# Graph layers in a software pipeline: one product with the wide scale on GpSimd instead of VectorE, and a new order of all engines

### What is the reference?

```python
# layer 0: two 1-D convolutions (the second has 17 taps), a message product with exp(-dist) * adj, a GRU cell
# layer 1: out = gate * norm * (adj @ (x @ theta * norm)) + (1 - gate) * (x @ W_h), then elu
# layer 2: h = layer_norm(x); x + relu((adj @ h) @ W_rel + b_rel + h @ W_root)
# layer 3:
agg = epsilon * x + adjacency @ x
h = agg @ W1 + b1                         # 128 -> 512, four chunks of 128 ("hidden")
h = silu(h * rsqrt(mean(h * h) + eps) * w)  # the wide scale "rms_wide" is the rsqrt of it
out = h @ W2 + b2
```

### What was edited?

The hidden chunk 3 is multiplied with `rms_wide` by GpSimd, with a signal of its own (`scaled_3_ready`), and VectorE no longer does it. The order of operations within a turn is new on TensorE, ScalarE, VectorE, GpSimd and in the DMA queue; banks, lags and the waits that guard buffers are set anew for it. In the W2 product of the last layer, chunks 2 and 3 now have lag 7, in the turn behind chunk 0. Every matmul of before is still there, with the same shape. On GpSimd no other operation is new. The operations that read or write chunk 3, the loop's range and the DMA queue:

```diff
-FIRST_TURN, LAST_LAG = -1, 9
+FIRST_TURN, LAST_LAG = -1, 8
...
 # sync
+                g = t.back(7)
+                if g.real:
+                    sp.wait_ge(result_ready, g.upto())
+                    sp.dma_start(d_out[:, g.n, :, :], result[:, :, :]).then_inc(stored, 16)
+                g = t.back(2)
+                if g.real:
+                    if g.past(1): sp.wait_ge(rows_summed, g.upto(1))
+                    sp.dma_start(adj_rows[:, :, :], d_adj_rows[:, g.n, :, :]).then_inc(rows_loaded, 16)
...
                 g = t.back(1)
                 if g.real:
+                    if g.past(4): sp.wait_ge(conv_rel_done, g.steps(2, 2, 4))
+                    if g.past(4): sp.wait_ge(adj_eps_ready, g.upto(4))
                     sp.dma_start(adj[g % 4][:, :, :], d_adj[:, g.n, :, :]).then_inc(adj_loaded[g % 4], 16)
...
 # vector
-                g = t.back(6)
-                if g.real:
-                    dve.wait_ge(rms_wide_ready, g.upto())
-                    dve.tensor_tensor(hidden[3][:, :, :], hidden[3][:, :, :], rms_wide[:, :, :], ALU.mult)
...
+                g = t.back(7)
+                if g.real:
+                    dve.scalar_tensor_tensor(out=silu[3][:, :, :], in0=silu[3][:, :, :], scalar=1.0, in1=hidden[3][:, :, :],
+                                             op0=ALU.add, op1=ALU.mult).then_inc(silu_ready, 1)
...
 # gpsimd
+                g = t.back(6)
+                if g.real:
+                    pool.wait_ge(rms_wide_ready, g.upto())
+                    pool.tensor_tensor(hidden[3][:, :, :], hidden[3][:, :, :], rms_wide[:, :, :], ALU.mult).then_inc(scaled_3_ready, 1)
...
 # scalar
+                g = t.back(6)
+                if g.real:
+                    act.wait_ge(scaled_3_ready, g.upto())
+                    act.activation(silu[3][:, :, :], hidden[3][:, :, :], ACT.Tanh, scale=half_rms[:, 3:4])
```

More of the change, by code:

```diff
@@ new lines, in turn @@
+                g = t.back(7)
+                if g.real:
+                    pe.wait_ge(silu_ready, g.steps(2, 4))
+                    per_graph(bank[7], lambda b: silu[2][:, b, :], lambda b: weight("W2", P, 2 * P), start=False, stop=False)
+                g = t.back(4)
+                if g.real:
+                    pe.wait_ge(h1n_ready, g.upto())
+                    turned(bank[1], h1n).then_inc(h1_turned, 1)
+                g = t.back(6)
+                if g.real:
+                    pe.wait_ge(square_ready, g.upto())
+                    turned(bank[5], square).then_inc(square_turned, 1)
@@ new lines, in turn @@
+                if g.real:
+                    pe.wait_ge(silu_ready, g.steps(3, 4))
+                    per_graph(bank[7], lambda b: silu[3][:, b, :], lambda b: weight("W2", P, 3 * P), start=False, stop=True)
+                g = t.back(4)
+                if g.real:
+                    pe.wait_ge(h1_steps, g.steps(1, 2))
+                    per_graph(bank[3], lambda b: h1[:, b, :], lambda b: weight("W_t")).then_inc(gate_done, 1)
+                g = t.back(5)
+                if g.real:
+                    pe.wait_ge(even_from_odd_ready, g.upto(-2))
+                    pe.wait_ge(h2nn_ready, g.upto())
+                    turned(bank[0], h2nn).then_inc(h2_turned, 1)
@@ new lines, in turn @@
+                g = t.back(7)
+                if g.real:
+                    pe.wait_ge(silu_ready, g.steps(4, 4))
+                    per_graph(bank[7], lambda b: silu[1][:, b, :], lambda b: weight("W2", P, 1 * P), start=False, stop=False).then_inc(out_1_done, 1)
+                g = t.back(4)
+                if g.real:
+                    pe.wait_ge(h1_lo_ready, g.upto())
+                    two_products(bank[6], h1_hi, h1_lo, hom_het_hi, hom_het_lo, 0).then_inc(hom_het_done, 1)
+                    if g.past(2): pe.wait_ge(square_summed, g.upto(2))
+                    two_products(bank[5], h1_hi, h1_lo, hom_het_hi, hom_het_lo, 2).then_inc(hom_het_done, 1)
@@ L474, in turn @@
                     pe.wait_ge(rel_0_ready, g.upto())
+                    for b in range(0, 2):
+                        last = pe.matmul(bank[5][:, b % 2 * 2 + 1, :], adj[g % 4][:, b, :], rel[:, b, :],
+                                         start=False, stop=True, skip_group_check=True)
+                    last.then_inc(conv_rel_done, 1)
                     for b in range(2, 4):
@@ L478, in turn @@
                     last.then_inc(conv_rel_done, 1)
[L479 to L482, removed]
                 g = t.back(3)
                 if g.real:
-                    pe.wait_ge(nmp_lo_ready, g.upto())
-                    split_product(bank[4][:, :, :], "hh", 2 * P, h0_hi[g % 2][:, :, :], h0_lo[g % 2][:, :, :]).then_inc(n_hidden_done, 1)
+                    split_product(bank[6][:, :, :], "ih", 3 * P + 0 * P, nmp_hi[:, :, :], nmp_lo[:, :, :], start=False, stop=False)
                     pe.wait_ge(x_conv_lo_ready, g.upto())
-                    split_product(bank[2][:, :, :], "ih", 0 * P, x_conv_hi[:, :, :], x_conv_lo[:, :, :], start=False)
-                    split_product(bank[2][:, :, :], "ih", 3 * P + 0 * P, nmp_hi[:, :, :], nmp_lo[:, :, :], start=False, stop=False).then_inc(r_nmp_done, 1)
-                    split_product(bank[5][:, :, :], "ih", 3 * P + 2 * P, nmp_hi[:, :, :], nmp_lo[:, :, :], stop=False)
+                    split_product(bank[6][:, :, :], "ih", 0 * P, x_conv_hi[:, :, :], x_conv_lo[:, :, :], start=False).then_inc(r_done, 1)
                 g = t.back(6)
@@ L508, in turn @@
+                    odd_conv_taps(bank[2][:, :, 0:HALF + 2], range(6, 8))
+                    odd_conv_taps(bank[2][:, :, 0:HALF + 2], range(4, 6)).then_inc(odd_conv_2_done, 1)
+                    if g.first: pe.wait_ge(pool_setup, CONV2_READY)
+                    if g.past(1): pe.wait_ge(gate_steps, g.steps(2, 2, 1))
+                    even_conv_taps(by_parity(bank[0]), range(0, 3))
                 g = t.back(3)
                 if g.real:
-                    split_product(bank[2][:, :, :], "ih", 1 * P, x_conv_hi[:, :, :], x_conv_lo[:, :, :], start=False)
@@ L511, in turn @@
[L511 removed]
+                    pe.wait_ge(left_square_ready, g.upto(-1))
+                    pe.wait_ge(gru_steps, g.steps(2, 2))
+                    turned(bank[3], gru).then_inc(gru_turned, 1)
                 g = t.back(2)
                 if g.real:
[L514 to L515 removed]
@@ L516, in turn @@
-                    if g.first: pe.wait_ge(pool_setup, CONV2_READY)
-                    if g.past(3): pe.wait_ge(x3_half_ready, g.steps(2, 2, 3))
-                    even_conv_taps(by_parity(bank[3]), range(0, 3))
-                    even_conv_taps(by_parity(bank[3]), range(6, 9))
-                g = t.back(3)
+                    pe.wait_ge(left_square_ready, g.upto())
+                    per_graph(bank[6], lambda b: left[:, b, :], lambda b: right[:, b, :]).then_inc(dist_done, 1)
+                g = t.back(5)
@@ new lines, in turn @@
+                g = t.back(4)
+                if g.real:
+                    act.wait_ge(h1_turned, g.upto())
+                    act.activation(h1[:, :, :], bank[1][:, :, :], ACT.Relu).then_inc(h1_steps, 1)
+                    act.activation(h1_hi[:, :, :], bank[1][:, :, :], ACT.Relu).then_inc(h1_steps, 1)
+                g = t.back(6)
+                if g.real:
+                    act.wait_ge(square_turned, g.upto())
+                    for b in range(PER):
+                        last = act.activation(square[:, b, :], bank[5][:, b, :], ACT.Copy, accum_out=square_sum[:, b:b + 1])
+                    last.then_inc(square_summed, 1)
@@ new lines, in turn @@
+                g = t.back(3)
+                if g.real:
+                    act.wait_ge(n_hidden_done, g.upto())
+                    act.activation(hidden_n[:, :, :], bank[7][:, :, :], ACT.Identity, bias=half_hh_n[:, :], scale=0.5).then_inc(hidden_n_ready, 1)
+                    act.wait_ge(rows_loaded, g.transfers(1))
+                    for b in range(PER):
+                        last = act.activation(adj_rows[:, b, :], adj_rows[:, b, :], ACT.Copy, accum_out=row_sum[:, b:b + 1])
+                    last.then_inc(rows_summed, 1)
+                    act.wait_ge(r_done, g.upto())
+                    act.activation(candidate[:, :, :], bank[6][:, :, :], ACT.Tanh, bias=gate_bias[:, 0:1], scale=0.5).then_inc(gate_steps, 1)
@@ L720, in turn @@
-                if g.real:
-                    act.wait_ge(h1_turned, g.upto())
-                    act.activation(h1[:, :, :], bank[2][:, :, :], ACT.Relu).then_inc(h1_ready, 1)
-                    act.activation(h1_hi[:, :, :], bank[2][:, :, :], ACT.Relu).then_inc(h1_hi_ready, 1)
-                g = t.back(6)
-                if g.real:
-                    act.wait_ge(square_turned, g.upto())
-                    for b in range(PER):
-                        last = act.activation(square[:, b, :], bank[1][:, b, :], ACT.Copy, accum_out=square_sum[:, b:b + 1])
-                    last.then_inc(square_summed, 1)
@@ L769, in turn @@
```

(179 more changed lines are left out.)

707 lines of the change are left out of this document (296 added, 411 removed).

### Where does the old version spend its time?

The page is one execution under the profiler, slowest core; times in us unless marked ns, Lnnn a source line. Parts: engine busy times, 40 slices in busy tenths (PEclk is TensorE's granted clock), DMA queues, the critical chain, the costliest instruction groups (busy, mean ns, idle before and its releaser), DMA issues.

```text
span 1225.9 us, 23727 instructions
## 1 busy us (share of the span) xinstructions
PE 1177.7 (96%) x8412; PEld 1095.9 (89%) x8412; DVE 1076.2 (88%) x3107; ACT 871.5 (71%) x2022; POOL 719.8 (59%) x718
## 2 busy tenths in 40 slices
PE   2999999999999999999999999999999999999876
PEld 2899999999999999999999999999999999999765
DVE  3479999999999999999999999999999999989985
ACT  1556877777787777787777778777777877777764
POOL 4346655666665665666566666556666656656441
PEclk9999999999999999999999999999999999999988
DMA  4010011100111110111110011111011111000000
GB/s 158 10 42 29 2 35 35 36 6 31 35 36 36 36 35 1 36 35 36 36 36 19 17 36 36 36 35 36 2 35 35 36 36 36 27 2 27 18 18 18
DMA packets 19270, 38.08 MB, mean 31 GB/s; under 512 B 2256, under 2 KB 2256, under 8 KB 19024
## 3 DMA queue, kind: packets, MB, share of 16 engines
q1 hardware_dynamic: 19152, 36.57, 9.1%
HBM read 28.18 MB, written 8.39 MB: 30 GB/s over the span
## 4 chain that ended last, share of the span: by engine, by line
PE 93%; DVE 4%; POOL 1%; DMA 1%; issue 1%; ACT 1%; SPq 0%; DVEq 0%; POOLq 0%
PE bank L355 23%; PE bank L372 20%; PE bank L373 20%; PE bank L374 20%; PE bank L361 6%; PE bank L476 1%; PE bank L366 1%; PE bank L480 1%; DMA rows<-in_rows_dram 1%; DVE h2nn L1096 1%; DVE hom L882 0%; POOL silu L1147 0%; DVE norm_stats L937 0%; DVE silu L1004 0%; POOL norm_scale L1232 0%
## 5 line engine op out<-in xcount | busy, mean ns | idle before, releaser
L372 PE MATMUL bank<-c_hi,weights_hi 128*128 128x256 f32 (+1 forms) x544 | 156.8, 288 | 0.0
L373 PE MATMUL bank<-c_lo,weights_hi 128*128 128x256 f32 (+1 forms) x544 | 156.6, 288 | 0.0
L374 PE MATMUL bank<-c_hi,weights_lo 128*128 128x256 f32 (+1 forms) x544 | 156.5, 288 | 0.0
L355 PE MATMUL bank<-weights,silu 128*128 128x128 f32 x1024 | 134.5, 281 | 11.8 <-DVE silu L1004 11.8
L355 PEld LDWEIGHTS bank<-weights,silu 128*128 128x128 f32 x1024 | 126.2, 197 | 13.7 <-DVE silu L1004 13.1
L708 ACT ACTIVATE c<-bank,bn_bias,bn_scale 128x512 f32<-128x512 f32 x32 | 24.9, 778 | 136.4 <-PE bank L374 136.4
L1225 POOL TENSOR_SCALAR deg_scale<-row_sum 128x4 f32<-128x4 f32 x32 | 72.8, 2276 | 61.2 <-ACT adj_rows L776 54.8
L372 PEld LDWEIGHTS bank<-c_hi,weights_hi 128*128 128x128 f32 x544 | 102.8, 189 | 3.0 <-issue 0.2
L373 PEld LDWEIGHTS bank<-c_lo,weights_hi 128*128 128x128 f32 x544 | 102.8, 189 | 2.6
L374 PEld LDWEIGHTS bank<-c_hi,weights_lo 128*128 128x128 f32 x544 | 103.1, 189 | 0.0
L1207 POOL TENSOR_TENSOR rms_scale<-mean_square,minus_half 128x4 f32<-128x4 f32 x32 | 32.6, 1019 | 114.6 <-DVE mean_square L1122 114.6
(11 more groups left out here) (244 smaller groups left out, 4517.2 us busy)
## 6 DMA issues: line engine op xcount, KB each, us to landing
x_in<-in_x_dram SPq DMA_DIRECT2D x32, 256.0 KB, 3.4
adj<-in_adj_dram SPq DMA_DIRECT2D x32, 256.0 KB, 3.5
adj_rows<-in_adj_rows_dram SPq DMA_DIRECT2D x32, 256.0 KB, 3.1
out_dram<-result SPq DMA_DIRECT2D x32, 256.0 KB, 2.1
perceptron<-in_split_dram SPq DMA_DIRECT2D x1, 1088.0 KB, 9.9
perceptron<-in_split_dram SPq DMA_DIRECT2D x1, 944.0 KB, 5.4
weights<-in_weights_dram SPq DMA_DIRECT2D x1, 640.0 KB, 6.4
rows<-in_rows_dram SPq DMA_DIRECT2D x1, 256.0 KB, 7.8
```

The costliest lines, as they stand in the source:

```text
L355: last = pe.matmul(out[:, b, :], lhs(b), rhs(b), start=start and b == 0, stop=stop, skip_group_check=True)
L372: pe.matmul(out, a_hi, hi, start=start, stop=False, skip_group_check=True)
L373: pe.matmul(out, a_hi, lo, start=False, stop=False, skip_group_check=True)
L374: return pe.matmul(out, a_lo, hi, start=False, stop=stop, skip_group_check=True)
```

### What were the times without the change?

| | before |
|---|---|
| time, median of 3 runs (lowest to highest) | 1228.41 us (1225.43 to 1229.88) |
| time of the profiled execution | 1227.63 us |
| its span | 1225.9 us |
| TensorE (PE) busy | 1177.7 us, 96%, 8412 matmuls |
| VectorE (DVE) busy | 1076.2 us, 88% |
| ScalarE (ACT) busy | 871.5 us, 71% |
| GpSimd (POOL) busy | 719.8 us, 59% |

### What did the forecast say?

The prediction took TensorE to bound the kernel, busy for 999.74 of the middle 1000 us. Only the drain gained: 1228.4 - 1.4 = 1227.0 us, with setup, fill and middle giving nothing; the range was 1219 to 1238 us.

### What happened to the run time?

The edit cost 3.1% of the run time.

The changed kernel took 1265.63 us (1264.4 to 1266.91) against 1227.01 us (1225.43 to 1229.88) for the kernel before, four runs of each: a ratio of 1.0312, with a 95% interval of 1.0287 to 1.0337. It is 38.6 us slower, outside the forecast range of 1219 to 1238 us. The profiled execution has a span of 1262.6 us, 36.7 us longer than that of the kernel before.

A forecast was written before the change was run, and what follows sets the result against it.

The forecast's parts named there:

- The multiplication buys nothing in the middle: Middle: taking one 718 ns multiplication per turn off VectorE, 23.0 us in all, gains nothing, as TensorE doesn't wait.
- The products are the same, in another order ... So the 1177.7 us stay.: TensorE, whole kernel: no matmul is added or removed, so its busy time stays at 1177.7 us.
- most lags are a turn's start put elsewhere: Order within a turn: most changed lags only relocate where a turn starts; given in support of TensorE's unchanged 1177.7 us.
- The way to the other side: Each turn: VectorE slower beside GpSimd, TensorE waits 0.3 us, time 1237 us; chance 0.22 for slower by over 0.5%.
- The drain: Last groups: two passes of the last layer, each up to 0.7 us shorter on VectorE, give 1.4 us.
- GpSimd's price: GpSimd, each turn: the multiplication takes about 1.28 us, 41 us more on an engine busy for 620.9 of 1000.

### Why was the prediction wrong?

**Main cause.** The new order closes a loop through three engines that is longer than TensorE's work in a turn: from the tanh of the r gate of the GRU 15.8 us of ScalarE without a gap down to h0_hi (its copy of the layer 0 input out of PSUM), then 5.0 us of VectorE down to h1n (the normed input of layer 1), whose transposes TensorE then waits for. The period of a turn, the time from one group to the next, went from 36.07 to 37.52 us. The 26 full turns make 37.5 us of that, nearly all of the measured 38.6 us. Shown by moving alone: with ScalarE's copy h0_hi put ahead of three operations (1.62 us) and nothing else touched, the changed kernel took 1227.14 us, a ratio of 0.9993 (0.9984 to 1.0002) to the kernel before; with it ahead of one operation (0.61 us) the period fell by 0.61 us, to 36.91 us, and the time was 1247.71 us.

**What makes the loop so long.** Two parts. VectorE stands idle for 1.41 us ahead of h0_lo (the remainder of h0_hi), as ScalarE does the exp of masked, the relu of message and a tanh before h0_hi. And h1n takes 2.51 us where it took 1.12, beside two large operations of GpSimd: with GpSimd's order alone changed so that they run earlier, h1n was back at 346 ns an operation and the kernel took 1237.56 us, 9.8 us above before instead of 38.6. The lengths fit: from r to the end of h1n it is 20.8 us in the changed kernel, 19.3 us with the copy moved past three operations and 19.5 us with GpSimd's order changed, and TensorE's matmuls beside it need 19.7 us. What the last of these runs still lost, 0.34 us in a turn, is the wait of TensorE's gram product for h0_lo.

**The multiplication buys nothing in the middle.** The forecast said so, "as TensorE doesn't wait", and for the multiplication it is right: in the old order, on GpSimd, it changed the time by a ratio of 1.0000 (0.9991 to 1.0010), and in the new order, back on VectorE, the kernel still took 1266.17 us.

**"The products are the same, in another order ... So the 1177.7 us stay."** This is the step that failed: the forecast carried TensorE's busy time over to the new order and let its middle stay free of waits. The work stayed, but from a TensorE 99.97% busy in the middle of the old order nothing follows for a new one. The share says that no wait reached TensorE; it doesn't say by how much. The old trace had that number: h1n was done 2.8 us ahead of its transposes. The new order spent it and more: the time from r to the end of h1n grew from 17.15 to about 20.8 us, and the matmuls that stand beside it shrank from 19.9 to 19.7 us (20.86 us up to the transposes, less the 1.15 us by which they stall), with 0.28 us more at the operation behind h1n. The forecast took "most lags are a turn's start put elsewhere" for a proof that the dependencies keep their slack, the time by which an input is early. They don't: what stood between two operations on each in-order engine had changed.

**The way to the other side.** It was named, "a wait of 0.3 us on TensorE in each of the 32 turns", with VectorE slowed beside GpSimd as one of its reasons. The kind was right and GpSimd's part in it too, but ScalarE's part, the late h0_hi, was not seen; the size was 1.45 us, nearly five times as much. The forecast priced the wait by no path: 0.3 us was a number without a row.

**The drain.** 1.4 us were to be gained from the shorter work of VectorE. With the multiplication alone on GpSimd the wait for silu stayed at 11.8 us and the time the same, so the gain from it is zero. The time ahead of the first and behind the last transposes of gru, the GRU's result, did get 1.8 us shorter in the changed kernel (132.0 instead of 133.8 us). That is the order's doing: it is 131.2 us in the new order with the multiplication back on VectorE, and 134.0 us in the old order with it on GpSimd. It is small beside the loss, and 1.0 us of it went again in the fill and drain turns between.

**GpSimd's price.** The multiplication was put at 1.28 us and took 1.71 us in the new order and 1.31 us in the old one; on neither engine did it matter for the time.

### What carries over to other kernels?

A bottleneck engine at 100% hides how near the others are. Before a new order is judged, take each path that leaves that engine and comes back to it, add up what the in-order engines do along it, and hold the sum against the bottleneck's own work between the two points: what is left is the slack. Where the path is longer, the loss is about (path - work) times the number of full turns, and a second wait behind it can add to that (0.28 us of the 1.45 us here). When a kernel of such a kind slows with no engine fuller, look at the period of one turn and at the chain of waits in one turn; an operation that stands on the path behind others that nobody waits for is often one line to move.

### What did the runs show of the hardware?

- A loss of time on TensorE can be larger than its idle time. TensorE's idle in the middle of the changed kernel was 1000 - 981.1 = 18.9 us, about half of the 38 us lost there; the weight loads showed 22.5 + 7.2 + 6.5 = 36.2 us in the same stretch. With the copy h0_hi ahead of one operation it was alike: 10.1 us of idle time, 22.1 us ahead of weight loads, and 0.84 us lost in each of the 27 turns of the stretch, 23 us. In these traces the gaps ahead of weight loads are the better count.
- A VectorE `tensor_scalar` with its input and output in SBUF, 344 ns beside GpSimd's operations of four columns, is held for up to 1316 ns beside one of GpSimd's on 128x512; in the kernel before it was h2nn, an operation of the same kind, that paid (659 ns in the mean), in the changed kernel h1n (631 ns), while h2nn took 348 ns there. The slowing goes with the place in the order, not with the operation. The Trainium skill, GPSIMD Engine Reference, section "Specifications", states that GpSimd shares its SBUF interfaces with VectorE, with contention for VectorE's two-port modes and for two SBUF inputs. The traces here agree for two SBUF inputs: c_lo, a difference of two SBUF tiles, took 685 ns before and 1385 ns in the mean after, when adj_eps and pair ran beside it. For the `tensor_scalar` they show the slowing, and not in which mode it ran.
- The period of a turn is steady to the nanosecond where TensorE sets it (36.073 or 36.074 us in 25 turns in a row), and varies a little where a chain through other engines does (37.50 to 37.53 us in 26 turns).
